# Three copies move from ScalarE to VectorE, and the products with V of one round move into the next batch

**Trace summary.** How to read it: one execution, slowest core, us unless ns; L and a number is a source line. 1 busy time by engine, 2 the same in 40 slices (tenths; PEclk the granted TensorE clock), 3 DMA queues, 4 the chain that set the end, 5 groups by cost and what they waited for, 6 DMA issues and landing times.

```text
span 447.2 us, 13091 instructions
## 1 busy us (share of the span) xinstructions
PE 398.4 (89%) x4094; PEld 235.1 (53%) x4094; DVE 321.0 (72%) x1041; ACT 332.8 (74%) x1171; POOL 213.0 (48%) x419
## 2 busy tenths in 40 slices
PE   3888999999999999999999999999988988969980
PEld 2364545564556455645564556455545545647860
DVE  4497858797879787878787879677976995652330
ACT  2277889788979797979798979797977797426840
POOL 5071371538244814571557165612461237675773
PEclk9998999999999999999999999999996999996995
DMA  8800231131113211320223021301030121467720
GB/s 256 278 21 2 69 87 37 48 95 43 55 50 91 56 39 54 87 70 25 58 82 85 10 61 32 95 0 19 28 95 1 37 74 38 155 217 198 209 89 25
DMA packets 41166, 34.37 MB, mean 77 GB/s; under 512 B 19718, under 2 KB 37263, under 8 KB 41136
## 3 DMA queue, kind: packets, MB, share of 16 engines
q1 hardware_dynamic: 36016, 24.10, 20.1%
q0 software_dynamic: 3456, 8.60, 5.4%
q10 hardware_dynamic: 1664, 1.32, 1.0%
HBM read 17.00 MB, written 10.57 MB: 62 GB/s over the span
## 4 chain that ended last, share of the span: by engine, by line
PE 54%; issue 13%; DVE 11%; ACT 10%; POOL 6%; DMA 3%; ACTq 1%; POOLq 0%; SPq 0%; DVEq 0%
PE scores_ps L855 14%; ACT probs L1178 8%; PE attn_ps L892 7%; DVE neg_max L1461 7%; PE scores_ps L1033 6%; PE misc_ps L747 6%; PE misc_ps L766 6%; PE misc_ps L779 6%; PE misc_ps L702 2%; PE scores_ps L871 2%; PE scores_ps L1015 2%; POOL v_scaled L620 2%; POOL out_x L682 2%; DMA wk<-in_L_xattn_w_k 1%; PE scores_ps L747 1%
## 5 line engine op out<-in xcount | busy, mean ns | idle before, releaser
L1178 ACT ACTIVATE probs<-scores_ps,neg_max 128x192 f32<-128x192 f32 (+7 forms) x512 | 251.5, 512 | 53.3 <-DVE neg_max L1461 48.2
L1461 DVE TENSOR_REDUCE neg_max<-scores_ps 128x1 f32<-128x192 f32 (+7 forms) x512 | 207.8, 443 | 62.1 <-PE scores_ps L871 61.5
L855 PE MATMUL scores_ps<-queriesT,keys 32*128 32x512 f32 (+7 forms) x1024 | 105.0, 449 | 10.8 <-ACT probs L1178 9.8
L1178 ACT ACTIVATION_READ_ACCUMULATOR probs<-scores_ps,neg_max 128x1 f32 x512 | 109.6, 214 | 0.0
L604 POOL TENSOR_TENSOR z_parted<-head_half,z_inv 128x16 f32<-128x16 f32 (+1 forms) x80 | 17.0, 212 | 169.1 <-DVE z_inv L1468 168.4
L892 PE MATMUL attn_ps<-probs,v_scaled 128*32 128x512 f32 (+7 forms) x1024 | 80.4, 421 | 1.4 <-POOL v_scaled L620 1.4
L855 PEld LDWEIGHTS scores_ps<-queriesT,keys 32*128 32x128 f32 x1024 | 48.1, 185 | 50.9 <-ACT probs L1178 43.0
L620 POOL TENSOR_TENSOR v_scaled<-v_rows,z_parted 128x128 f32<-128x128 f32 x128 | 49.6, 403 | 16.3 <-POOL z_parted L604 14.0
L1033 PE MATMUL scores_ps<-expertT,hT 128*128 x156 | 43.5, 404 | 2.6 <-issue 0.9
L871 PEld LDWEIGHTS scores_ps<-causal_bf,mask_rows 32*128 32x128 bf16 x640 | 23.4, 93 | 23.8 <-issue 14.0
L682 POOL DMA_INDIRECT out_x<-probs x30 | 29.4, 981 | 12.2 <-issue 6.4
(11 more groups left out here) (194 smaller groups left out, 467.1 us busy)
## 6 DMA issues: line engine op xcount, KB each, us to landing
ctx_in<-in_ctx SPq DMA_DIRECT2D x8, 512.0 KB, 3.6
probs<-regions SPq DMA_DIRECT2D x30, 130.0 KB, 2.6
x_ring<-in_x SPq DMA_DIRECT2D x7, 512.0 KB, 3.8
keys<-stage SPq DMA_DIRECT2D x112, 32.0 KB, 2.1
queriesT<-stage SPq DMA_DIRECT2D x14, 256.0 KB, 2.4
expert_rows<-in_L_ffn_expert_w SPq DMA_DIRECT2D x1, 2048.0 KB, 13.1
x_ring<-regions SPq DMA_DIRECT2D x9, 130.0 KB, 2.1
regions<-padding ACTq DMA_DIRECT2D x4, 130.0 KB, 3.2
```

Source lines behind the costliest of these rows:

```text
L855: product = nc.tensor.matmul(score_columns(tiles[g] + m, queries(kb)), keys[h][rows, kb].rearrange("p s k -> p (s k)"), queriesT[h][rows, ...
L1178: nc.scalar.activation(probs[:, slot, g, 0:L], score_columns(n, L), ACT.Exp, bias=neg_max[:, slot, g:g + 1], accum_out=z_sum[:, slot, g:g ...
L1461: nc.vector.tensor_reduce(neg_max[:, blk % RING, g:g + 1], score_columns(n, queries(KEY_BLOCKS[blk % NKB])), AX_X, ALU.max, negate=True).t ...
```

**Starting point.**

| what | value |
|---|---|
| median of 3 runs | 445.5 us (444.47 to 446.93) |
| profiled execution | 448.98 us, span 447.2 us |
| TensorE (PE) busy | 398.4 us (89%) |
| ScalarE (ACT) busy | 332.8 us (74%) |
| VectorE (DVE) busy | 321.0 us (72%) |
| GpSimd (POOL) busy | 213.0 us (48%) |
| chain that ended last | PE 54%, issue 13%, DVE 11%, ACT 10%, POOL 6% |

**Reference program.**

```python
score = jnp.einsum('bhqd,bhkd->bhqk', qh, kh) / jnp.sqrt(jnp.float32(nd))
score = jnp.where(causal, score, -jnp.inf)
attn = jax.nn.softmax(score, axis=-2)
out = jnp.einsum('bhqk,bhkd->bhqd', attn, vh)
...
x = x + jnp.tanh(g_xattn[0]) * attention(_layernorm(x), ctx_1024)
x = x + jnp.tanh(g_ffn[0]) * experts(_layernorm(x))
```

**Change tried.** VectorE instead of ScalarE stages the projected keys (K1) and queries (Q1) of the second half, and copies the second half of attnT. The products with V of round 7 of a batch (the eighth) go from round 9 of that batch to round 0 of the next, between the two transposes of xhat; the last batch, which has no next, keeps its own where they were.

```diff
@@ first_iteration and iteration of TensorE, round 9
                 scores(b, 9, False)
-                times_v(b, 7)
                 project(c, Q1)
@@ iteration of TensorE, round 0
                 scores(b, 0, False)
                 transpose_xhat(c, 0)
+                times_v(f, 7)
+                transpose_xhat(c, 1)
                 times_v(f, 8)
-                transpose_xhat(c, 1)
@@ iteration of ScalarE
-                        if (rnd, g) == (1, 1) and not first:
-                            copy_attn(f, 1)
...
-                        if (rnd, g) == (9, 0) and not last:
-                            stage_proj(c, K1)
-                        if (rnd, g) == (9, 3) and not last:
-                            stage_proj(c, Q1)
@@ VectorE
+            def stage_second(c, j):
+
+                a, h = PROJ[j]
+                dve.wait_ge(proj_filled[j], c + 1)
+                if not (isinstance(c, int) and c < 2):
+                    dve.wait_ge(half_loaded[h], 16 * HALF_DMAS * (c - 1))
+                nc.vector.tensor_scalar(stage[:, j, :], bank("proj", j, c), (bk if a == "k" else bq)[:, h:h + 1],
+                                        None, ALU.add).then_inc(proj_staged[j], 1)
...
+            def copy_second_attn(b):
+                dve.wait_ge(pv_done, BLOCKS * b + NKB * KD)
+                nc.vector.tensor_copy(attnT[:, 1, :], attn_ps[:]).then_inc(attn_copied[1], 1)
+
             def finishing(f, at):
+                if at == (1, 2):
+                    copy_second_attn(f)
@@ iteration of VectorE
+                        if prep and (rnd, g) == (9, 0):
+                            stage_second(b + 1, K1)
                         maxes(b, rnd, g)
+                if prep:
+                    stage_second(b + 1, Q1)
```

More of the change, by code:

```diff
@@ L950, in first_iteration @@
                 scores(0, 9, True)
-                times_v(0, 7)
                 project(1, Q1)
```

**Forecast.** TensorE was taken to set the pace, working 41.97 of 43.85 us per batch. Waits of 1.21 us per seam, less 0.7 remaining, gave about 0.5 us, 3.6 us over seven seams: 441.9 us, range 439.8 to 445.0.

**After the run.** The kernel now needs 1.2% less time.

The changed kernel takes 440.46 us in the median (438.79 to 440.7), the kernel before 444.99 us beside it (443.96 to 446.93). The ratio is 0.9881, with a 95% interval of 0.9851 to 0.9911: about 1.2% faster.

The account below looks back on a forecast made before the run.

Parts of the forecast that it names:

- the wait for the keys: At the seam, before the last projection: TensorE's wait for the second half's staged keys, about 0.7 us instead of 0.53.
- 1.21 us of waits per seam: Between two batches TensorE waits three times: 0.53 us for keys, 0.26 and 0.42 us for exponentials.
- the wait of 0.26 us in round 1: Before the scores of round 1, for an exponential of round 0; the moved products were to cover its 0.26 us.
- The 1.9 us between a batch and its busy time: Per batch: TensorE works 41.97 of 43.85 us, so about 1.9 us were to be had.
- the wait of 0.42 us in round 2: Scores of round 2, for an exponential of round 1; ScalarE without its 0.58 us attnT copy covers most of it.
- the sum: Per seam between two batches: 1.21 - 0.7 gives a gain of about 0.5 us.
- seven seams alike: About 0.5 us at each of seven seams, 3.6 us together; the last batch, transposing experts, perhaps a little less.
- The other side that was named: Round 2's output projection: VectorE's attnT copy delays maxima and the ctxT copy; a new 0.7 us wait, 446.8 us.

**Why the prediction had the direction right and the gain too small.**

**The main cause.** At each seam between two batches TensorE, which sets the pace, waited for three results of ScalarE: staged keys, an exponential for the scores of round 1, one for those of round 2. The moved products with V of round 7 now stand before the scores of round 1, which take 1.30 us instead of 1.98; with the copy of attnT on VectorE the scores of round 2 take 1.63 us instead of 2.09; the wait for the keys grew from 0.53 to 0.86 us. So a batch takes 42.99 us instead of 43.85. Each part was run by itself, against 43.85 us: staging the second half's keys and queries on VectorE gives 43.22 us per batch (the kernel took 441.03 us), copying attnT there 43.31 (440.84 us), moving the products 44.20 (449.45 us). Both moves to VectorE without the move of the products give 42.74 us (437.8 us, against 440.46 us of the whole change).

**Right: where the time lies.** The prediction took 1.21 us of waits per seam, 0.53 for the keys, 0.26 in round 1 and 0.42 in round 2, and said that the last two would go, the second for the most part, while the first would grow to 0.7. At a seam of the middle batches TensorE no longer sits idle before the scores, and the wait for the keys is 0.86 us.

**Wrong in size: the wait of 0.26 us in round 1.** This is the step that failed: the prediction let the moved products cover this wait, and counted it by its row. The stretch of scores that holds it took 1.98 us with the wait and takes 1.30 without, so the wait cost 0.68 us. In the last batch, where the same scores did not wait, they took 1.30 us in the kernel before too. With the products moved alone, the batch grew by only 0.35 us though the wait for the keys grew by 1.00: these scores gave 0.68 back. The reason lies in the way they run. A round multiplies, for each of four pairs of heads, a narrow and a wide block of keys; first come the four narrow products, then the four wide ones. Each uses 32 rows of the array, and they run beside one another: eight matmuls on 32 rows with 512 columns took 1.14 us, four on all 128 rows with as many columns 1.96. They stand in order in TensorE's list, so when the fourth narrow one waits for its bank, the four wide ones behind it wait too. Before, three narrow products ran by themselves for 0.44 us, which counts as busy, and all the wide ones came after the wait. So a part of the price stands in the busy time: it fell by 0.5 us per batch, without a matmul less. The 1.9 us between a batch and its busy time, which the prediction took for all there was to be had, are no upper limit for the same reason. The Trainium skill says the same of both halves of this, in "TensorE: Matmul & The Clock Gate": the section "The mechanism" has tiles in different row groups overlap, and "Step-by-step: what each phase is for" has the matmuls stay in program order. The trace agrees with the first by the 1.14 and 1.96 us, and with the second by the 1.30 and 1.98.

**Half right: the wait of 0.42 us in round 2.** The prediction had ScalarE cover most of it. The stretch of scores lost 0.46 us, from 2.09 to 1.63, but scores of the same shapes in round 7 take 1.19 in both kernels. By this measure the wait cost 0.90 us, and 0.44 of it is left without a row that shows TensorE idle.

**A little off: the wait for the keys.** It was put at 0.7 us with a copy of 0.68. Adding a bias per partition takes VectorE 0.74 us, and TensorE starts 0.14 us after the end of it, so it is 0.86.

**What the sum should have been.** 0.53 + 0.68 + 0.46 - 0.86 = 0.81 us per seam instead of 0.5; measured 0.86.

**Wrong: seven seams alike.** The prediction multiplied by seven and let the last seam, where experts are transposed, give a little less. By its waits it gave nothing: TensorE's waits there add up to 2.88 us before and 3.77 after. VectorE now waits for the last projection to stage the queries, and its next work queues behind that, so TensorE waits 1.73 us instead of 1.10 for a step of VectorE called `past`; and behind VectorE's copy of attnT a wait of 0.61 us for its copy of the experts is new. The parts show which is which: the first wait was 1.67 us with the staging moved, alone or with the copy of attnT, and 1.10 us with the copy of attnT moved alone; the second was 0.62 us with the copy of attnT moved alone, and absent with the staging moved alone. With 0.98 us at the first seam (from the scores of round 9 to the end of those of round 2, 14.19 to 13.21 us), five times 0.86 and 0.89 lost at the last, the sum is 4.4 us; the median shows 4.5. That the forecast of 3.6 came as near as it did is luck: a seam was put too low and their number too high.

**Not said: that the move of the products costs time.** The prediction treated the moved products as what covers the wait of round 1, though by its own figures they open 0.7 us to cover 0.26. They cover 0.68 us and open 0.86 us in front of the last projection, where they had hidden VectorE's staging of the keys. With them put back a batch is 0.25 us shorter.

**The other side that was named did not come at the middle seams.** VectorE's copy of attnT, 0.68 us in round 1, did not make the output projection wait: the copy of ctxT still ends 0.12 us before it starts. Its like came at the last seam, as told above.

**What stays open.** The sum of 4.4 us comes from one profile of each kernel, and in the last batch the granted clock fell at other places in each: between VectorE's last two copies of logitsT the kernel before took 46.18 us with a clock of 0.81 in 15 us of it, the changed kernel 45.39 us with 0.89. So what the last seam costs at equal clock is not measured. The clock does not explain why the gain stayed under the 6.0 us of seven seams at 0.86: it cost the kernel before more there, and of the launches with a mean clock of 0.979 to 0.986, the kernel before (beside the experiments) took 443.99 to 445.69 us and the changed one 438.79 to 440.7. The launch times do not tell the whole change from its parts: copying attnT alone and staging alone gained 4.8 and 4.6 us, more than six seams at their 0.54 and 0.63 us per batch give, with intervals of 2.6 to 8.3 and 1.8 to 7.8 us. The parts are told apart by the batch alone.

**What to carry to other kernels.**

A wait inside a run of small matmuls that overlap can cost more than its idle time, here 0.68 us for 0.26: compare the whole stretch, from its first matmul to the next operation, with a stretch of the same shape that did not wait. That also finds waits that no row shows, as the 0.44 us left in round 2. When a copy moves to an engine that ends it earlier, the work that hid the copy should stay where it is: here the copies alone gave 1.1 us per batch, and moving the products as well took 0.25 of it back. A wait that is covered at one place by work taken from another has to be paid for by what that work covered there. And a gain per batch is multiplied only by the seams that are alike: look at the first and the last one by themselves.

**What the runs showed of the hardware that was not expected.**

- The wait of one pair of heads for its bank stretched a group of eight overlapped score products and their masks from 1.30 to 1.98 us, with only 0.26 us shown as idle.
- VectorE took 0.74 us to add a bias per partition to 128x512 values out of PSUM, and 0.68 us for a plain copy of as many; ScalarE took 0.69 and 0.58.
- The granted clock fell for some microseconds at places that differ from profile to profile: between 30 and 50 us it was 0.91 in the profile of the kernel before and 1.00 in that of the changed one. In the last batch it was 0.50, which is 1.2 GHz, from 338 to 344 us in the kernel before and from 326 to 328 us in the changed one.
